# Attention in alternating steps with three banks for pieces and three for scores, the causal mask as a select of GpSimd, and the expert ranking's lane table in four parts

## The chip, the cores and the metric

One core of one Trainium2 chip. The metric is the device time of one execution in microseconds (us). TensorE (PE) multiplies, VectorE (DVE) and ScalarE (ACT) read PSUM and compute elementwise, GpSimd (POOL) works on SBUF alone, SyncE (SP) issues transfers.

## The reference, cut to what matters

A macaron layer on x of 8 x 1024 tokens, 512 wide: half a mixture of experts, causal attention, half the same mixture again.

```python
x = x + 0.5 * ffn(layernorm(x)); x = x + attn(layernorm(x)); x = x + 0.5 * ffn(layernorm(x))
# attn: 16 heads of 32, rotary tables, one softmax over keys
q, k, v = rope(x @ wq.T), rope(x @ wk.T), x @ wv.T
scores = where(triu(ones(t, t), k=1), -inf, q @ k.T * scale); y = (softmax(scores) @ v) @ wo.T
# ffn: 8 experts, two chosen per token, weights renormalised
out = sum over e of combine[:, e, None] * (x @ Wa[e] @ Wb[e])
```

## The kernel before

The program has three phases, one behind the other: `feed_forward`, `attention_phase`, `feed_forward`. Each feed-forward routes (logits), ranks (`rank_phase`) and runs the experts (`expert_phase`).

**Attention** goes by units: one batch `b` and one group `g` of four heads (GH = 4), 32 units. The work of four units overlaps. While unit u computes its softmax, PE also makes, for unit u+1, the row maxima; ACT and POOL split the rotated q and k of u+2 into a high and a low part; and at the end of u PE projects q and k of u+3, which DVE multiplies with the tables (`rope`) and POOL adds (`mix`). SP stores the parts to `rope_tmp` (`store_rope`) and, once the unit's last scores are done and all four stores have landed, issues six transfers that fill qs and ks of u+2 (`place`). qs and ks have two slots each.

A unit has twelve steps `STEPS` (qb, kt): 512 queries against 128 keys, with the queries before the keys left out (`first_query`), so widths of 512, 384, 256, 128 on the diagonal. Step t on PE: `scores` of step t+1 for two heads into two banks (`hp` 0), then for the other two; ACT takes exp of two heads at once into `probs` (`exps`); `weigh` multiplies `probs` with v and then with ones, four heads side by side in 32 columns each, into pv_bank and den_bank. On the eight steps with a diagonal block two bf16 matmuls per half (L1618) first write the mask into the bank and the scores are added. After step 3 ACT copies the sums away (`sums_copy`).

The softmax needs each query's maximum beforehand. It is made in 48 **pieces** per unit (`PIECES`, 12 per head, up to 512 keys): PE multiplies q and k into one of two banks (L1585), DVE takes the maximum (L1467 with the mask on the diagonal, L1470 without). `slot_pieces` spreads the 48 over the steps in proportion to their widths, and within a step over four slots: behind either half of the scores and behind either half of the weighing. At the end `row_max` negates, PE turns the result (L1590), ACT copies it (L1348) and a DMA from ACT's queue writes it as one more row of qs. The unit's first score waits for that row. DVE also inverts the denominators (`invert`, L1486): in steps 5 and 6 and at the end.

In a batch's first unit DVE also normalises the next batch's x: moments in steps 0 to 3, the inverse root in step 6 (L1427 to L1435), the scaling in steps 8 to 11; its transposes follow the unit. Behind a batch's last unit PE makes v of the next batch.

The first unit's pieces are made ahead of all units, 48 in a row.

**Ranking** gives each token pair a slot. DVE builds `in_tile` (64 x 91), `ids` (two tables, L751 and L752) and `in_lane` (64 x 128, L753), in bf16, and PE multiplies them in 64 matmuls (L779); from the result come the row numbers `s.idx`. Then the expert phase begins: POOL clears `xg` (L855), makes an identity, and issues the first gathers (L843).

In each engine's block the order of the code is the order of the work. The lines that set the order around the change:

```python
SLOTS = (0, 1, 4, 8, 12)
s_bank = [psum[:, 0:2], psum[:, 2:4]]
w_bank = [psum[:, 4], psum[:, 5]]
                    pe.wait_ge(mx_read, u.at(NP, c - 1))
                    pe.wait_ge(exp_done, u.at(2 * NS, 2 * t + hp - 1))
```

## Time and profile before

| what | us |
|---|---|
| median of three runs (lowest, highest) | 3679.4 (3674.96, 3681.76) |
| profiled execution, its own time | 3675.17 |
| its span | 3673.5 |
| PE, DVE, ACT, POOL busy | 3184.9, 2236.6, 1339.6, 976.5 |
| mean granted clock of PE, share of full speed | 0.92 |

Attention's steady part is the stretch from 790 to 2810. The rankings are at about 194 to 256 and 3220 to 3281. Busy times come from records of single instructions; matmuls overlap in a pipeline, so PE's busy share is higher than the share of its peak.

### The profile page before, as it was taken

To read this page: it belongs to the slowest core of one execution; us is meant where nothing else is said; L and a number is where in the kernel's file an instruction comes from. 1 tells how busy PE (TensorE), PEld (TensorE's weight loads), DVE (VectorE), ACT (ScalarE), POOL (GpSimd) and SP (SyncE) were. 2 spreads that over 40 slices of the span, in tenths; PEclk is the share of its full clock that TensorE was granted. 3 is DMA by queue.
4 is the path that set the end of the run, shared out by engine and by line. 5 is a ranking of instruction groups with operands and counts; after the bars stand their busy time and mean duration, and the time that the engine had idled before them with its cause. 6 is when DMAs were issued, how large, how long until landed. Compare 5 with 4: busy or idle time off the path is not lost. (4 is left out here: it accounts for less than half of the span.)

```text
span 3673.5 us, 55071 instructions
## 1 busy us (share of the span) xinstructions
PE 3184.9 (87%) x19930; PEld 2118.8 (58%) x19930; DVE 2236.6 (61%) x5503; ACT 1339.6 (36%) x2390; POOL 976.5 (27%) x926
## 2 busy tenths in 40 slices
PE   5629998689999999999999999999987777739998
PEld 3428888545555554554645545545543555628887
DVE  6766666466756656656567476576554444366665
ACT  5503333123434334344343343343334333303333
POOL 4324554212112212211211212112110332115554
PEclk7759999779999999999999999999999878859999
DMA  8723331534343433533534434335240644213331
GB/s 280 259 26 97 105 104 54 172 98 133 99 112 112 119 117 101 147 87 91 146 87 116 123 93 135 105 90 135 81 110 33 208 161 138 92 15 107 106 104 43
DMA packets 195909, 416.80 MB, mean 113 GB/s; under 512 B 39718, under 2 KB 48934, under 8 KB 195648
## 3 DMA queue, kind: packets, MB, share of 16 engines
q1 hardware_dynamic: 164992, 345.31, 32.0%
q0 software_dynamic: 29120, 67.45, 5.8%
q8 instruction: 168, 2.75, 0.3%
q10 hardware_dynamic: 1536, 0.53, 0.1%
q14 instruction: 93, 0.76, 0.1%
HBM read 267.27 MB, written 173.80 MB: 120 GB/s over the span
## 5 line engine op out<-in xcount | busy, mean ns | idle before, releaser
L1360 ACT ACTIVATE att_probs<-banks 128x1024 f32<-128x1024 f32 (+3 forms) x768 | 588.8, 813 | 851.6 <-PE banks L1621 849.8
L1467 DVE CUSTOM_DVE_ANT_0 banks<-banks,att_hide_k 128x128 f32<-128x128 f32 (+3 forms) x1024 | 496.1, 502 | 507.0 <-PE banks L1585 502.7
L1585 PE MATMUL banks<-att_ks,att_qs 96*128 96x512 f32 (+3 forms) x1536 | 546.9, 410 | 35.5 <-DVE att_mxp L1467 24.6
L1585 PEld LDWEIGHTS banks<-att_ks,att_qs 96*128 96x128 f32 x1536 | 280.7, 193 | 499.9 <-DVE att_mxp L1467 316.0
L1621 PE MATMUL banks<-att_qs,att_ks 97*128 97x512 f32 (+3 forms) x1536 | 431.3, 382 | 0.2 <-ACT att_probs L1360 0.2
L1470 DVE TENSOR_REDUCE att_mxp<-banks 128x1 f32<-128x512 f32 x512 | 352.0, 687 | 83.6 <-PE banks L1585 82.2
L1299 POOL TENSOR_TENSOR att_ra<-att_ra,att_roped_hi 128x512 fp32r<-128x512 f32 x128 | 160.9, 1277 | 815.8 <-ACT att_roped_hi L1341 815.8
L1641 PE MATMUL banks<-att_probs,att_v 128*32 128x512 f32 (+3 forms) x3072 | 342.2, 518 | 0.3 <-ACT att_acc L1368 0.3
L1641 PE MATMUL banks<-att_probs,att_ones 128*32 128x512 f32 (+3 forms) x3072 | 330.6, 502 | 0.0
L1305 POOL TENSOR_TENSOR att_acc<-att_acc,att_den 128x512 f32<-128x512 f32 x64 | 82.2, 1284 | 724.5 <-DVE att_den L1486 724.5
L1621 PEld LDWEIGHTS banks<-att_qs,att_ks 97*128 97x128 f32 x1536 | 256.8, 197 | 29.7 <-ACT att_probs L1360 16.5
L922 DVE SCALAR_TENSOR_TENSOR ffn_expert_hs<-banks,ffn_expert_xg,ffn_expert_hc 128x128 f32<-128x128 f32 x364 | 111.1, 346 | 231.9 <-ACT ffn_expert_hc L883 231.9
L1486 DVE RECIPROCAL att_den<-att_den 128x128 f32<-128x128 f32 x256 | 228.4, 924 | 31.1 <-ACT att_den L1367 31.1
L981 PE MATMUL banks<-ffn_wa,ffn_expert_xh 128*128 x1456 | 220.4, 294 | 1.5 <-ACT ffn_expert_xh L876 1.5
L883 ACT ACTIVATE ffn_expert_hc<-banks,ffn_expert_xg 128x128 f32<-128x128 f32 x364 | 113.8, 364 | 290.5 <-PE banks L988 290.5
L466 PE MATMUL banks<-ffn_route_wo,ffn_route_yh 128*128 128x512 f32 x256 | 116.7, 456 | 106.7 <-POOL ffn_route_yl L265 85.0
L1573 PE MATMUL banks<-att_xh,att_wqk 128*128 128x512 f32 x512 | 205.7, 402 | 2.4 <-DVE att_xl L1445 1.8
L988 PE MATMUL banks<-ffn_wa,ffn_expert_xl 128*128 x1456 | 188.0, 273 | 19.1 <-issue 19.1
L1618 PE MATMUL banks<-att_hide_q,att_ident_b 128*128 128x128 bf16 x1024 | 151.0, 231 | 61.3 <-DMA att_qs<-att_mrow 24.6
L1574 PE MATMUL banks<-att_xl,att_wqk 128*128 128x512 f32 x512 | 203.0, 396 | 0.0
L1575 PE MATMUL banks<-att_xh,att_wqk 128*128 128x512 f32 x512 | 202.9, 396 | 0.0
L843 POOL DMA_INDIRECT ffn_expert_xg<-x_rows,ffn_idx x182 | 187.1, 1028 | 59.3 <-issue 59.3
(224 smaller groups left out, 5658.6 us busy)
## 6 DMA issues: line engine op xcount, KB each, us to landing
att_qs<-rope_tmp SPq DMA_DIRECT2D x96, 512.0 KB, 6.9
att_ks<-rope_tmp SPq DMA_DIRECT2D x96, 512.0 KB, 13.5
ffn_route_x<-x SPq DMA_DIRECT2D x32, 1024.0 KB, 6.7
x_rows<-ffn_route_x SPq DMA_DIRECT2D x32, 1024.0 KB, 6.7
att_wqk<-weight_parts SPq DMA_DIRECT2D x32, 1024.0 KB, 5.4
rope_tmp<-att_roped_hi SPq DMA_DIRECT2D x64, 512.0 KB, 3.0
rope_tmp<-att_ra SPq DMA_DIRECT2D x64, 512.0 KB, 3.0
att_xt<-x SPq DMA_DIRECT2D x16, 1024.0 KB, 9.4
```

The source lines that it names most:

```text
L981: nc.tensor.matmul(bank[:, 2 * e * RANK:2 * (e + 1) * RANK], xh[:, t % 2, k], wa[:, bass.ds(off[e] + k * 2 * RANK, 2 * RANK)], start=e == ...
L988: mm = nc.tensor.matmul(bank[:, 2 * e * RANK:(2 * e + 1) * RANK], xl[:, t % 2, k], wa[:, bass.ds(off[e] + k * 2 * RANK, RANK)], start=Fals ...
L1360: nc.scalar.activation(probs[:, t % 2, 2 * hp:2 * hp + 2, first:QB], s_bank[hp][:, :, first:QB], ACT.Exp, scale=SCALE).then_inc(exp_done, 1)
L1467: nc.vector.tensor_tensor_reduce(out=bank, in0=bank, in1=hide_k[:, QB - (k1 - k0):], scale=1.0, scalar=-BIG, op0=ALU.add, op1=ALU.max, acc ...
L1470: nc.vector.tensor_reduce(out, bank, AX.X, ALU.max).then_inc(mx_read, 1)
L1486: ins = nc.vector.reciprocal(den[:, j, q], den[:, j, q])
L1573: nc.tensor.matmul(bank, wqk[:, r, 0, k], xh[:, k, t], start=k == 0, stop=False)
L1574: nc.tensor.matmul(bank, wqk[:, r, 0, k], xl[:, k, t], start=False, stop=False)
L1575: mm = nc.tensor.matmul(bank, wqk[:, r, 1, k], xh[:, k, t], start=False, stop=k == KT - 1)
L1585: nc.tensor.matmul(w_bank[c % 2][:, 0:k1 - k0], qs[0:3 * HD, u.g % 2, h, i * P:(i + 1) * P], ks[0:3 * HD, u.g % 2, h, k0:k1], start=True, ...
L1621: mm = nc.tensor.matmul(s_bank[hp][:, h % 2, first:QB], ks[0:3 * HD + 1, u.g % 2, h, kt * P:(kt + 1) * P], qs[0:3 * HD + 1, u.g % 2, h, qb ...
L1641: mm = nc.tensor.matmul(bank[rows, first:QB], w, probs[:, t % 2, h, first:QB], start=opening, stop=kt == (qb + 1) * QB // P - 1, skip_grou ...
```

## The change

In attention:

- The steps of the second query block alternate between a full block and a diagonal one.
- The eight banks are dealt out anew: three for scores, three for pieces (`RING = 3`), two for the sums. A score fills one bank, and exp works on one head instead of two. A score waits for the exp three scores back, a piece for the maximum three pieces back.
- The mask matmuls go. After the exps of a diagonal step POOL clears the block above the diagonal in `probs` with one `affine_select` over four heads, and the weighing waits for it.
- The slots are even, one ahead of each score; nothing stands between the two halves of a weighing.
- POOL's other work is spread: `mix` of the second half and the low parts of the first go behind step 3, the normalising of the first sums behind step 7, the last low parts behind step 9.

In the feed-forwards: ACT makes the first half of `ids` instead of DVE; `in_lane` is made in four parts, and the matmuls of a part start with it; `xg` and one identity live on from the ranking, and `xg` is cleared there.

```diff
+XG = 6
+    def keep_gathered(self, keep):
+        self.ident = keep("ident", [P, P], F32)
+        self.xg = keep("xg", [P, XG, ROW], F32)
...
+            nc.gpsimd.memset(s.xg[:], 0.0).then_inc(xg_zeroed, 1)
+            pool.wait_ge(xg_zeroed, 1)
...
+            act.wait_ge(consts_ready, 4)
+            act.wait_ge(tile_ready, 1)
+            nc.scalar.activation(ids[:, :, 0], in_tile[:], ACT.Copy, scale=own1[:]).then_inc(lane_id_ready, 1)
...
-            nc.vector.tensor_scalar(ids[:, :, 0], in_tile[:], own1[:], None, ALU.mult)
             nc.vector.tensor_tensor(ids[:, :, 1], in_tile[:], col_no[:].unsqueeze(2).to_broadcast([P, n, tiles]), ALU.mult)
-            nc.vector.tensor_tensor(in_lane[:], part[:, 0].unsqueeze(2).to_broadcast([P, n, P]),
-                                    lanes[:].unsqueeze(1).to_broadcast([P, n, P]), ALU.is_equal).then_inc(ids_ready, 1)
+            for c in range(CHUNKS):
+                own_cols = slice(c * n // CHUNKS, (c + 1) * n // CHUNKS)
...
             for j in range(n):
+                if j % (n // CHUNKS) == 0:
+                    pe.wait_ge(ids_ready, j // (n // CHUNKS) + 1)
...
-            nc.gpsimd.memset(xg[:], 0.0).then_inc(xg_zeroed, 1)
-            nc.gpsimd.memset(ident[:], 0.0).then_inc(zeroed, 1)
...
-STEPS = [(qb, kt) for qb in range(SEQ // QB) for kt in range((qb + 1) * QB // P)]
+NT = QB // P
+STEPS = [(0, kt) for kt in range(NT)] + [(1, kt) for pair in range(NT) for kt in (pair, NT + pair)]
...
-SLOTS = (0, 1, 4, 8, 12)
+SLOTS = (0, 1, 2, 3, 4)
+RING = 3
...
-        s_bank = [psum[:, 0:2], psum[:, 2:4]]
-        w_bank = [psum[:, 4], psum[:, 5]]
+        s_bank = [psum[:, i] for i in range(RING)]
+        w_bank = [psum[:, RING + i] for i in range(RING)]
...
+            def hide(u, t):
+                first = first_query(t)
+                block = probs[:, t % 2, :, first:first + P]
+                pool.wait_ge(exp_done, u.at(GH * NS, GH * t + GH))
+                nc.gpsimd.affine_select(out=block, in_=block, compare_op=ALU.is_ge, fill=0.0, base=0,
+                                        pattern=[[0, GH], [1, P]], channel_multiplier=-1).then_inc(hidden, 1)
...
+                for t in range(NS):
+                    if diagonal(t):
+                        hide(u, t)
+                    if t == NT - 1 and exists(u.plus(2)):
+                        mix(u.plus(2), 1)
+                        rope_los(u.plus(2), 0)
+                    if t == 7:
+                        normalise_y(u, 0)
+                    if t == 9 and exists(u.plus(2)):
+                        rope_los(u.plus(2), 1)
                 normalise_y(u, 1)
                 if exists(u.plus(3)):
-                    mix(u.plus(3))
+                    mix(u.plus(3), 0)
...
+                for h in range(GH):
+                    n = GH * t + h
+                    act.wait_ge(s_filled, u.at(GH * NS, n + 1))
+                    if h == 0 and t >= 2:
 
                         act.wait_ge(pv_done, u.at(NS, t - 1))
-                    nc.scalar.activation(probs[:, t % 2, 2 * hp:2 * hp + 2, first:QB], s_bank[hp][:, :, first:QB],
-                                         ACT.Exp, scale=SCALE).then_inc(exp_done, 1)
+                    nc.scalar.activation(probs[:, t % 2, h, first:QB], s_bank[n % RING][:, first:QB], ACT.Exp,
+                                         scale=SCALE).then_inc(exp_done, 1)
...
+                if c >= RING:
+                    pe.wait_ge(mx_read, u.at(NP, c - RING + 1))
...
+                if n >= RING:
 
+                    pe.wait_ge(exp_done, u.at(GH * NS, n - RING + 1))
...
-                diag = kt * P >= qb * QB
-                if diag:
-                    for i in range(2):
-                        nc.tensor.matmul(s_bank[hp][:, i, first:first + P], ident_b[:], hide_q[:], start=True, stop=False,
-                                         skip_group_check=True)
...
+                    for h in range(GH):
+                        pieces(u, t, h)
+                        if t + 1 < NS:
+                            score(u, t + 1, h)
                     weigh(u, t, pv_bank)
-                    pieces(u, t, 2)
                     weigh(u, t, den_bank)
-                    pieces(u, t, 3)
```

On PE, step 5 of a unit reads before as follows: `att_ks,att_qs` are pieces, `att_qs,att_ks` scores, `att_probs` the two halves of a weighing.

```order
L1621 MATMUL banks<-att_qs,att_ks 128x512 x4
L1585 MATMUL banks<-att_ks,att_qs 128x512 x2
L1641 MATMUL banks<-att_probs,att_v 32x512 x4
L1585 MATMUL banks<-att_ks,att_qs 128x128
L1585 MATMUL banks<-att_ks,att_qs 128x512
L1641 MATMUL banks<-att_probs,att_ones 32x512 x4
L1585 MATMUL banks<-att_ks,att_qs 128x256
L1585 MATMUL banks<-att_ks,att_qs 128x512
```

The same step of the change:

```order
L1615 MATMUL banks<-att_ks,att_qs 128x512
L1645 MATMUL banks<-att_qs,att_ks 128x512
L1615 MATMUL banks<-att_ks,att_qs 128x512
L1615 MATMUL banks<-att_ks,att_qs 128x128
L1645 MATMUL banks<-att_qs,att_ks 128x512
L1615 MATMUL banks<-att_ks,att_qs 128x512
L1645 MATMUL banks<-att_qs,att_ks 128x512
L1615 MATMUL banks<-att_ks,att_qs 128x256
L1615 MATMUL banks<-att_ks,att_qs 128x512
L1645 MATMUL banks<-att_qs,att_ks 128x512
L1666 MATMUL banks<-att_probs,att_v 32x512 x4
L1666 MATMUL banks<-att_probs,att_ones 32x512 x4
```

All six pieces now stand among the scores, and the weighing is in one.

On POOL, one unit before is low parts (L1299), normalising (L1305) and mix (L1292, L1293):

```order
L1299 TENSOR_TENSOR att_ra<-att_ra,att_roped_hi 128x512 x4
L1305 TENSOR_TENSOR att_acc<-att_acc,att_den 128x512 x2
L1292 TENSOR_TENSOR att_ra<-att_ra,att_rb 128x512
L1293 TENSOR_TENSOR att_ra<-att_ra,att_rb 128x512
L1292 TENSOR_TENSOR att_ra<-att_ra,att_rb 128x512
L1293 TENSOR_TENSOR att_ra<-att_ra,att_rb 128x512
```

One unit of the change on POOL:

```order
L1320 AFFINE_SELECT att_probs<-att_probs 128x4x128 x4
L1307 TENSOR_TENSOR att_ra<-att_ra,att_rb 128x512
L1308 TENSOR_TENSOR att_ra<-att_ra,att_rb 128x512
L1313 TENSOR_TENSOR att_ra<-att_ra,att_roped_hi 128x512 x2
L1320 AFFINE_SELECT att_probs<-att_probs 128x4x128 x2
L1326 TENSOR_TENSOR att_acc<-att_acc,att_den 128x512
L1320 AFFINE_SELECT att_probs<-att_probs 128x4x128
L1313 TENSOR_TENSOR att_ra<-att_ra,att_roped_hi 128x512 x2
L1320 AFFINE_SELECT att_probs<-att_probs 128x4x128
L1326 TENSOR_TENSOR att_acc<-att_acc,att_den 128x512
L1307 TENSOR_TENSOR att_ra<-att_ra,att_rb 128x512
L1308 TENSOR_TENSOR att_ra<-att_ra,att_rb 128x512
```

Eight selects (L1320) came in, and the rest moved between them.

## Rows read from the trace of the kernel before

**Rows 1.** Attention in one window: engines busy, clock, DMA share, GB/s.

```profile
790.00:2810.00 2020.00, 1925.16 (x12216) 1067.21 (x12213) 1269.89 (x3268) 779.68 (x1148) 374.54 (x296) 0.98 0.38 107
```

**Rows 2.** Timeline of PE, start of a unit: start, us, row, wait.

```profile
1492.50 0.28 PE L1618 MATMUL banks<-att_hide_q,att_ident_b 128*128 128x128 bf16 x2 [0.71 <-DMA att_qs<-att_mrow]
...
1495.96 1.06 PE L1641 MATMUL banks<-att_probs,att_v 128*32 128x512 f32 x8
...
1497.82 0.28 PE L1618 MATMUL banks<-att_hide_q,att_ident_b 128*128 128x128 bf16 x2
```

**Rows 3.** Timeline of PE, a full step.

```profile
1510.24 0.56 PE L1585 MATMUL banks<-att_ks,att_qs 96*128 96x256 f32 x2
1510.64 1.09 PE L1621 MATMUL banks<-att_qs,att_ks 97*128 97x512 f32 x4
1511.57 0.65 PE L1585 MATMUL banks<-att_ks,att_qs 96*128 96x512 f32 x2
...
1515.36 1.09 PE L1621 MATMUL banks<-att_qs,att_ks 97*128 97x512 f32 x4
```

**Rows 4.** Timeline, DVE picking up the piece of 1510.24.

```profile
1510.67 0.43 DVE L1467 CUSTOM_DVE_ANT_0 banks<-banks,att_hide_k 128x256 f32<-128x256 f32 x1 [0.37 <-PE banks L1585]
```

**Rows 5.** Groups of DVE in attention: count, busy us, mean ns, idle before.

```profile
L1470 DVE TENSOR_REDUCE att_mxp<-banks 128x1 f32<-128x512 f32 x494 | 339.6, 687 | 76.7 <-PE banks L1585 75.3
...
L1467 DVE CUSTOM_DVE_ANT_0 banks<-banks,att_hide_k 128x128 f32<-128x128 f32 x246 | 75.2, 306 | 295.5 <-PE banks L1585 292.2
```

**Rows 6.** Timeline of the DMA queue of SyncE, two units.

```profile
1477.12 1.28 SPq L1234 DMA_DIRECT2D att_qs<-rope_tmp  x3
...
1534.19 1.28 SPq L1234 DMA_DIRECT2D att_qs<-rope_tmp  x3
```

**Rows 7.** Timeline of PE, scores of a masked step.

```profile
1520.26 0.29 PE L1618 MATMUL banks<-att_hide_q,att_ident_b 128*128 128x128 bf16 x2
...
1521.54 0.62 PE L1585 MATMUL banks<-att_ks,att_qs 96*128 96x512 f32 x2
```

**Rows 8.** Groups of ScalarE in attention, two shapes of exp.

```profile
L1360 ACT ACTIVATE att_probs<-banks 128x1024 f32<-128x1024 f32 x370 | 360.3, 1029 | 428.2 <-PE banks L1621 428.1
...
L1360 ACT ACTIVATE att_probs<-banks 128x512 f32<-128x512 f32 x124 | 67.3, 595 | 124.9 <-PE banks L1621 124.9
```

**Rows 9.** Groups of GpSimd: a select of 128 columns.

```profile
L858 POOL TENSOR_SCALAR_AFFINE_SELECT ffn_expert_ident<-ffn_expert_ident 128x128 f32<-128x128 f32 x2 | 0.6, 292 | 0.3
```

**Rows 10.** Timeline, the gap in a batch's first unit.

```profile
1602.23 1.28 POOL L1305 TENSOR_TENSOR att_acc<-att_acc,att_den 128x512 f32<-128x512 f32 x1 [0.97 <-DVE att_den L1486]
1602.24 1.28 DVE L1429 TENSOR_TENSOR att_newton<-att_rstd 128x8 f32<-128x8 f32 x1
...
1604.98 0.33 PE L1585 MATMUL banks<-att_ks,att_qs 96*128 96x128 f32 x1 [1.62 <-DVE att_mxp L1467]
```

**Rows 11.** Windows around that gap.

```profile
1600.00:1610.00 10.00, 8.16 (x41) 4.54 (x42) 7.14 (x21) 2.81 (x4) 2.53 (x3) 0.85 0.35 131
1610.00:1620.00 10.00, 9.83 (x63) 3.94 (x66) 6.47 (x20) 2.37 (x5) 0.00 (x0) 0.81 0.01 2
```

**Rows 12.** DMA issues of the whole run: count, KB, us to landing.

```profile
rope_tmp<-att_ra SPq DMA_DIRECT2D x64, 512.0 KB, 3.0
```

**Rows 13.** Instructions of the piece line in the prologue.

```profile
L1585 PE MATMUL banks<-att_ks,att_qs x48: 327/580/796, 720.4 to 753.7; 96*128 96x512 f32 x24, 96*128 96x128 f32 x8, 96*128 96x256 f32 x8, 96*128 96x384 f32 x8
```

**Rows 14.** Timeline of the first ranking and its first gather.

```profile
231.17 1.74 DVE L751 TENSOR_SCALAR ffn_rank_ids<-ffn_rank_in_tile,ffn_rank_own 128x5824 bf16<-128x5824 bf16 x1
...
238.96 8.68 DVE L753 TENSOR_TENSOR ffn_rank_in_lane<-ffn_rank_part,ffn_rank_lanes 128x8192 bf16<-128x8192 f32 x1
...
247.69 7.28 PE L779 MATMUL banks<-ffn_rank_ids,ffn_rank_in_lane 128*128 128x182 bf16 x64 [26.18 <-DVE ffn_rank_in_lane L753]
...
256.80 2.68 POOL L855 MEMSET ffn_expert_xg<- 128x3096 f32 x1 [56.54 <-POOLq L536]
...
260.62 1.19 POOL L843 DMA_INDIRECT ffn_expert_xg<-x_rows,ffn_idx  x1 [0.57 <-issue]
```

More of the change, by code:

```diff
@@ L534, in rank_phase @@
     n, tiles = s.n, s.tiles
-    PB = 4
+    PB, CHUNKS = 4, 4
     with ExitStack() as ctx:
@@ L1061, in first_query, with diagonal @@
     return max(kt * P - qb * QB, 0)
+def diagonal(t):
+    qb, kt = STEPS[t]
+    return kt * P >= qb * QB
+DIAGONALS = [t for t in range(NS) if diagonal(t)]
 def slot_pieces(t, slot):
@@ L1272, in _ @@
             nc.gpsimd.memset(ident[:], 0.0).then_inc(zeroed, 1)
[L1273 removed]
             nc.gpsimd.memset(hide_k[:], 0.0).then_inc(zeroed, 1)
[L1275 removed]
             nc.gpsimd.memset(ones[:], 1.0).then_inc(y_stored[0], 1)
             nc.gpsimd.memset(eps_col[:], LN_EPS).then_inc(y_stored[1], 1)
[L1279 to L1282 removed]
+            pool.wait_ge(zeroed, 2)
@@ new lines, in rope_los @@
+            def rope_los(u, f):
+                for r in range(2):
+                    pool.wait_ge(rope_hi, u.at(4, 2 * f + r + 1))
+                    nc.gpsimd.tensor_tensor(ra[:, f, r].bitcast(F32R), ra[:, f, r], roped_hi[:, r].bitcast(F32),
+                                            ALU.subtract).then_inc(rope_lo, 1)
+            def hide(u, t):
[4 more added lines that the diff above has]
+                                        pattern=[[0, GH], [1, P]], channel_multiplier=-1).then_inc(hidden, 1)
@@ L1463, in piece_max @@
                 dve.wait_ge(mx_filled, u.at(NP, c + 1))
-                bank, out = w_bank[c % 2][:, 0:k1 - k0], mxp[:, h, c % len(PIECES):c % len(PIECES) + 1]
+                bank, out = w_bank[c % RING][:, 0:k1 - k0], mxp[:, h, c % len(PIECES):c % len(PIECES) + 1]
                 if k1 == (i + 1) * P:
@@ L1651, in body @@
                     pe.wait_ge(xl_ready, u.b * ST + 2 * ST)
-                scores(u, 0, 0)
-                scores(u, 0, 1)
+                for h in range(GH):
+                    score(u, 0, h)
                 for t in range(NS):
-                    if t + 1 < NS:
-                        scores(u, t + 1, 0)
-                    pieces(u, t, 0)
-                    if t + 1 < NS:
-                        scores(u, t + 1, 1)
-                    pieces(u, t, 1)
+                    for h in range(GH):
+                        pieces(u, t, h)
+                        if t + 1 < NS:
+                            score(u, t + 1, h)
                     weigh(u, t, pv_bank)
-                    pieces(u, t, 2)
                     weigh(u, t, den_bank)
-                    pieces(u, t, 3)
                 if exists(u.plus(3)):
```

116 lines of the change are left out of this document (47 added, 69 removed).

## The prediction

> **What bounds the kernel now.** I read the page first, then the stages by windows. Attention holds 2020 of the 3673.5 us, and TensorE (PE) is recorded busy for 1925 of them at a mean clock of 0.98 [rows 1]. That looks like an engine with nothing to give, so the next view was the timeline of PE inside one unit (one batch, four heads). A matmul's record runs from issue to drain, so I measure from the start of one row to the start of the next. The unit starts at 1492.50 and its first weighing at 1495.96: 3.46 us for sixteen short matmuls. A weighing of 512 queries, values and ones back to back, takes 1495.96 to 1497.82 = 1.86 us [rows 2]. In a full step, four scores take 1510.64 to 1511.57, the start of the row under them: 0.93, or 0.23 each. With the weighing of 1.86 and six pieces of about 0.19 (0.23 for the wide ones, less for narrow ones) that would be 3.9 us. Scores to scores take 1510.64 to 1515.36 = 4.72 us [rows 3]. The missing 0.8 us sits in the pieces: pairs of them stand between the halves of a weighing and share two banks, and a bank is free only when VectorE (DVE) has read it. A piece that starts on PE at 1510.24 [rows 3] is picked up by DVE at 1510.67 [rows 4], 0.43 later. DVE records 0.69 for 512 columns and 0.31 for 128 [rows 5]; a head has four reductions of 512 and eight masked ones, two of each width from 128 to 512, so the mean is (4 x 0.69 + 8 x 0.50)/12 = 0.56, less about 0.08 by which neighbours overlap: 0.49. Two banks allow a piece every (0.43 + 0.49 + 0.19)/2 = 0.55 at best, and less often when pieces come in bursts.
>
> From one unit to the next another bound takes over. SyncE issues the six transfers that fill the next qs and ks when a unit's last scores are through, at 1477.12 [rows 6]; the row of maxima lands behind them on the same DMA engines, and PE waits 0.71 us for it, until 1492.50 [rows 2]. That is 15.4 us from issue to start, whatever PE does in between. Only what shortens the stretch from a unit's start to that issue, 1492.50 to 1534.19 [rows 6] or 41.7 us, shortens such a unit.
>
> **The change, part by part.** *Mask matmuls.* On eight of the twelve steps 8 bf16 matmuls go. With them, scores of 512 columns take 1520.26 to 1521.54 = 1.28 us [rows 7], without them 0.93: 0.35 per such step, some 2.5 us of PE per unit.
>
> *Order and piece banks.* In a full step pieces and scores now alternate, then comes the whole weighing. At its start all three piece banks are free, as DVE had the 1.86 us of the weighing. Pieces 1 to 3 go at 0, 0.42 and 0.61; DVE starts at 0.43 and has read them at about 1.05, 1.5 and 2.0; so pieces 4 to 6 go at 1.1, 1.6 and 2.1, and the last score ends at 2.5. With 1.86 that makes 4.4 (4.72 before). DVE then sets the step, not PE's 3.9.
>
> *Scores in three banks.* Exp now works on one head. It records 1.03 for 1024 columns and 0.60 for 512 [rows 8], less the overlap about 0.5: four cost 2.0 for 1.9, and ScalarE has slack. Score 4 of a step waits for exp 1 of the same step, which is through 0.45 + 0.6 after score 1: before the last piece. At a unit's start nothing covers this: exps start at 0.5, 1.0, 1.5, 2.0, the fourth ends at 2.6, then comes the select.
>
> *GpSimd's select.* It keeps or clears 4 x 128 values per partition. The nearest rows are a select of 128 columns at 0.29 [rows 9] and a two-input operation on 512 at 1.28 [rows 10]. Bounds 0.3 to 1.3; I take 0.7, between one and four of the first, as its fixed part is paid once. Weighing 0 then starts at 3.4 (3.46 before). On the other masked steps the weighing comes 2 us or more after the last exp, save on the last step, with 0.5 to spare beyond the select. Mix, the low parts and the normalising are queued among the selects on GpSimd; it is busy 375 of 2020 us [rows 1]. The last low part leaves it about 4.0 us after weighing 8 begins and its store lands 3.0 later [rows 12]; the last score of the unit comes at about 7 as well. So the six transfers are issued when they could be, but only just.
>
> *Sum over a unit.* Start to weighing 0: 3.4. Weighing to weighing 3.1, 2.6, 2.6, 3.1 in the first half, where exps and the den/acc copies set the pace; then 4.4, 4.55, 4.3, 3.9, 3.5, 3.45 to the last score, and 0.25 to the issue. That is 39.2 against 41.7: 2.5 us, in 31 units 78. Where PE has the batch's V or turns behind the unit, the transfers don't bind and the shorter tail (0.45) counts too, in 15 units: 7. Together 85.
>
> *First unit of a batch.* PE waits 1.62 us at 1604.98 [rows 10] and the clock averages 0.85 and 0.81 over 20 us [rows 11]; at the lower level PE does half as much, so 1.5 + 1.9 = 3.4 us are lost with it. DVE was in the inverse root: an operation on 8 columns took 1.28 us, as long as GpSimd's normalising that began with it [rows 10]. The change puts that normalising behind the select of step 7, and the third bank covers more of DVE's absence. I take back 3.5 of the 5.0 us in seven units: 25. The Trainium skill ("SBUF — State Buffer", Who interferes with whom) says that a DVE operation with two SBUF inputs and a GpSimd instruction that reads SBUF exclude each other for a whole instruction; the row agrees. By that rule the eight selects of a unit could block few DVE operations, since a piece's maximum reads PSUM and at most one SBUF input.
>
> *Clock at a unit's start.* New are 3.4 us with about 1.65 of matmuls, after a wait for the row that grows from 0.71 to about 1.1. The mean of 0.98 [rows 1] makes some 80 us at the lower level, of which the seven gaps account for 7 x 6.8 = 48; the rest lies in about ten short spells of 3.4. I expect such a spell, 1.7 lost, at 16 more starts: 27 lost (0 to 50).
>
> *Pieces of the first unit.* 48 pieces with nothing between start from 720.4 to 753.7 with two banks, 0.70 apart [rows 13]. With three, DVE sets 0.49: 10 saved.
>
> *Ranking.* DVE loses L751, 1.74; ScalarE does it in about 5 us, at the rate of [rows 8], under the operation of about 6.2 that DVE has next (it ends where L753 starts). Four parts of in_lane cost 0.2 more. 64 matmuls of 7.28 used to follow the 8.68 of in_lane [rows 14]; now 48 lie under it and the last 16, 1.85, behind: 5.4 less. With DVE's 1.5 that is 6.9; for both phases I take 13. The clearing of xg, at 256.80, and ident's leave the path to the first gather at 260.62 [rows 14]: 3.3 earlier, twice, 6.5.
>
> Sum: 85 + 25 - 27 + 10 + 13 + 6.5 = 112. The profiled execution took 3675.2 us beside its span of 3673.5, 4 below the median of 3679.4 and within the spread of the three runs. 3675.2 - 112 = 3563.
>
> **Rivals.** (a) *The rope chain holds the next unit.* Were the select 1.3 and the DMA slower, rope would be stored 1.3 after the last score, the six transfers would go that much later, and a unit would gain 1.2 instead of 2.5: 31 x 1.3 = 40, 3603. For it: both ends are level in my sum, and [rows 6] show that nothing absorbs a late issue. Against: GpSimd is mostly idle.
> (b) *More is got back.* If the clock falls no oftener and the batches' first units get their whole 5.0 us: 3563 - 27 - 10 = 3526; a wait-free step 5 and 6 would make it 3515.
> (c) *Slower: the select.* It has no cover before weighing 0, 0.5 at the last step, and 1.3, 1.5, 1.7 at three others. At 3.1 us instead of 0.7 a unit loses 2.4 + 1.9 + 1.1 + 0.9 + 0.7 = 7.0, in all 224: 3787. It decides from about 2.2 us, where a unit loses the 3.5 that the rest gains. For it: GpSimd's other operations are slow, and no select on 4 x 128 stands in the trace. Against: 0.29 for 128.
> (d) *The third bank buys nothing,* because DVE's pieces and its inverses set the steps already: then masks and order give about 1 us per unit, with the ranking's 20: 3625.
>
> **How the numbers follow.** Forecast 0.50 (3530 to 3595), (a) 0.17, (b) 0.17, (c) 0.08, (d) 0.08. The range 3505 to 3630 takes in (a), (b) and (d) and leaves out (c) and the far ends. A difference under 0.2% can't be told from none here. Faster by more: 0.92. Within: 0.01, and slower: 0.07, both of (c).
>
> **What would show it.** Weighing to weighing about 4.4 in full steps; a select of 0.6 to 0.8; the first weighing 3.4 after a unit's first score; 39.2 from there to the six transfers; PE's wait for the row at 1.1 or more; more spells at the lower clock at the starts; the gap in a batch's first unit under 1 us; the ids some 7 us sooner. I am wrong if the select is above 1.3, if scores wait for exps within full steps, or if the transfers go out well after the last score.

## The result, and the profile after

The changed kernel takes 3583.4 us in the median of four runs (3578.9 to 3593.4), the kernel before 3680.1 of four (3675.0 to 3681.8). The ratio is 0.9745, 95% interval 0.9726 to 0.9764: 94 us less. The forecast was 3563, 112 below the profiled execution of before. The profiled execution took 3578.9 beside a span of 3576.9; against the span before, 3673.5, that is 96.6 us less. It is this difference that is taken apart here. Times inside a unit count weighings from 0.

The window of attention, against [rows 1] (PE, PEld, DVE, ACT, POOL busy, then the clock):

```profile
790.00:2710.00 1920.00, 1818.49 (x11048) 1036.21 (x11048) 1207.66 (x3204) 844.78 (x1852) 527.28 (x537) 0.97 0.40 113
```

ScalarE (ACT) is busier (exps of one head), GpSimd (POOL) too (selects), TensorE (PE) has lost the mask matmuls, and the clock stands at 0.97 for 0.98.

The start of a unit on PE, against [rows 2], and GpSimd's select in it:

```profile
1447.79 0.97 PE L1645 MATMUL banks<-att_qs,att_ks 97*128 97x512 f32 x3 [0.40 <-DMA att_qs<-att_mrow]
1448.97 2.29 PE L1645 MATMUL banks<-att_qs,att_ks 97*128 97x512 f32 x5 [0.22 <-ACT att_probs L1390]
1451.24 1.06 PE L1666 MATMUL banks<-att_probs,att_v 128*32 128x512 f32 x8
```

```profile
1450.46 0.63 POOL L1320 TENSOR_SCALAR_AFFINE_SELECT att_probs<-att_probs 128x512 f32<-128x512 f32 x1 [3.53 <-ACT att_probs L1390]
```

The first weighing comes 3.45 after the first score (3.4 forecast, 3.46 before). The select takes 0.63 (0.7 forecast), and all 256 of them have a mean of 634 ns. The wait for the row of maxima is 0.40, not 1.1.

A full step on PE, from weighing 5 to weighing 6, against [rows 3]:

```profile
1467.88 1.06 PE L1666 MATMUL banks<-att_probs,att_v 128*32 128x512 f32 x8
1468.76 1.04 PE L1666 MATMUL banks<-att_probs,att_ones 128*32 128x512 f32 x8
1469.73 0.44 PE L1615 MATMUL banks<-att_ks,att_qs 96*128 96x384 f32 x1
...
1471.43 0.39 PE L1615 MATMUL banks<-att_ks,att_qs 96*128 96x256 f32 x1
1472.10 0.44 PE L1615 MATMUL banks<-att_ks,att_qs 96*128 96x384 f32 x1 [0.28 <-DVE att_mxp L1497]
1472.38 0.34 PE L1645 MATMUL banks<-att_qs,att_ks 97*128 97x384 f32 x1
1472.65 1.06 PE L1666 MATMUL banks<-att_probs,att_v 128*32 128x512 f32 x8
```

From weighing to weighing that is 4.77, forecast 4.55. The fifth and sixth piece leave 0.67 apart, because VectorE (DVE) has not read their banks: three wide pieces stand close together ahead of them.

The issue of the six transfers, against [rows 6], after the last score at 1487.37:

```profile
1487.67 0.32 SPq L1255 DMA_DIRECT2D att_qs<-rope_tmp  x1
```

That is 39.88 after the start, forecast 39.2, before 41.7: this unit gives 1.8 and not 2.5.

The gap in a batch's first unit on PE, against [rows 10], and the clock around it, against [rows 11]:

```profile
1557.18 0.50 PE L1615 MATMUL banks<-att_ks,att_qs 96*128 96x512 f32 x1 [1.60 <-DVE att_mxp L1497]
```

```profile
1550.00:1560.00 10.00, 8.12 (x52) 3.82 (x51) 8.62 (x25) 5.03 (x10) 1.92 (x2) 1.00 0.14 52
1560.00:1570.00 10.00, 9.58 (x68) 4.72 (x71) 10.00 (x30) 4.62 (x12) 4.08 (x4) 1.00 0.22 81
```

The wait is as long as before, 1.60 for 1.62, where a gap under 1 us was expected. What changed is the clock behind it: 1.00 and 1.00, before 0.85 and 0.81.

The ranking, against [rows 14]:

```profile
237.29 8.89 DVE L771 TENSOR_TENSOR ffn_rank_in_lane<-ffn_rank_part,ffn_rank_lanes 128x2048 bf16<-128x2048 f32 x4
239.72 7.98 PE L800 MATMUL banks<-ffn_rank_ids,ffn_rank_in_lane 128*128 128x182 bf16 x64 [18.23 <-DVE ffn_rank_in_lane L771]
247.73 0.35 DVE L777 COPY ffn_rank_found<-banks 128x182 f32<-128x182 f32 x1 [1.36 <-PE banks L800]
250.36 1.19 POOL L860 DMA_INDIRECT ffn_xg<-x_rows,ffn_idx  x1 [47.51 <-SPq L813]
```

The ids are found 7.3 earlier (255.01 before) and the first gather leaves 10.3 earlier.

**Where the 96.6 us are.** The first unit starts 20.2 earlier (769.14 to 748.89). The stretch from there to the last unit's start is 70.6 shorter. What follows the last unit's start is 5.7 shorter: the second ranking and gather give 9.6, the last unit takes back 3.8 (all rounded).

### The profile page after: what moved, and what is told of

It reads as the page before. It is cut to its first block and busy times, and to the rows that moved or that the text cites. A ratio compares the mean times of both kernels' runs of the same rounds, so it can differ in the third digit from the quotient of the medians.

```text
span 3576.9 us, 54303 instructions
## 1 busy us (share of the span) xinstructions
PE 3102.8 (87%) x18906; PEld 2097.5 (59%) x18906; DVE 2191.0 (61%) x5507; ACT 1435.5 (40%) x3160; POOL 1137.8 (32%) x1174
## 5 line engine op out<-in xcount | busy, mean ns | idle before, releaser
L1390 ACT ACTIVATE att_probs<-banks 128x512 f32<-128x512 f32 (+3 forms) x1536 | 675.2, 500 | 717.3 <-PE banks L1645 713.2
L1615 PE MATMUL banks<-att_ks,att_qs 96*128 96x512 f32 (+3 forms) x1536 | 569.0, 405 | 49.4 <-DVE att_mxp L1497 34.7
L1645 PE MATMUL banks<-att_qs,att_ks 97*128 97x512 f32 (+3 forms) x1536 | 535.1, 378 | 52.5 <-DMA att_qs<-att_mrow 24.6
L1320 POOL TENSOR_SCALAR_AFFINE_SELECT att_probs<-att_probs 128x512 f32<-128x512 f32 x256 | 162.4, 634 | 1142.5 <-ACT att_probs L1390 1142.5
L1645 PEld LDWEIGHTS banks<-att_qs,att_ks 97*128 97x128 f32 x1536 | 289.9, 194 | 164.9 <-ACT att_probs L1390 78.0
L933 DVE SCALAR_TENSOR_TENSOR ffn_expert_hs<-banks,ffn_xg,ffn_expert_hc 128x128 f32<-128x128 f32 x364 | 111.4, 347 | 230.4 <-ACT ffn_expert_hc L894 230.3
L860 POOL DMA_INDIRECT ffn_xg<-x_rows,ffn_idx x182 | 187.4, 1030 | 153.2 <-SPq L813 94.9
L894 ACT ACTIVATE ffn_expert_hc<-banks,ffn_xg 128x128 f32<-128x128 f32 x364 | 113.7, 363 | 289.2 <-PE banks L999 289.2
L1666 PEld LDWEIGHTS banks<-att_probs,att_ones 128*32 128x32 f32 x3072 | 102.6, 114 | 166.0 <-issue 155.0
L999 PEld LDWEIGHTS banks<-ffn_wa,ffn_expert_xl 128*128 128x128 f32 x1456 | 180.0, 193 | 23.0 <-issue 23.0
```

Source lines behind the costliest of these rows:

```text
L999: mm = nc.tensor.matmul(bank[:, 2 * e * RANK:(2 * e + 1) * RANK], xl[:, t % 2, k], wa[:, bass.ds(off[e] + k * 2 * RANK, RANK)], start=Fals ...
L1390: nc.scalar.activation(probs[:, t % 2, h, first:QB], s_bank[n % RING][:, first:QB], ACT.Exp, scale=SCALE).then_inc(exp_done, 1)
L1615: nc.tensor.matmul(w_bank[c % RING][:, 0:k1 - k0], qs[0:3 * HD, u.g % 2, h, i * P:(i + 1) * P], ks[0:3 * HD, u.g % 2, h, k0:k1], start=Tru ...
L1645: nc.tensor.matmul(s_bank[n % RING][:, first:QB], ks[0:3 * HD + 1, u.g % 2, h, kt * P:(kt + 1) * P], qs[0:3 * HD + 1, u.g % 2, h, qb * QB ...
L1666: mm = nc.tensor.matmul(bank[rows, first:QB], w, probs[:, t % 2, h, first:QB], start=opening, stop=kt == (qb + 1) * QB // P - 1, skip_grou ...
```

## The experiments

"Unit" is the time from the first score to the last in a unit that the clock left alone. "Lower clock" is the time at the lower level of TensorE's granted clock, from the first unit's start to the last one's. The first units of the batches are left out. In experiments 2 and 4 the clock left none of the others alone, and "unit" there is the shortest of them, with a spell at the lower level inside; in experiments 3, 5 and 6 it rests on one or two units.

| kernel | median us | ratio to before (95%) | unit | lower clock |
|---|---|---|---|---|
| before | 3680.1 | 1 | 41.3 | 99 |
| changed | 3583.4 | 0.9745 (0.9726 to 0.9764) | 39.6 | 104 |
| 1 ranking and gather only | 3654.2 | 0.9939 (0.9925 to 0.9952) | 41.3 | 109 |
| 2 two piece banks | 3849.7 | 1.0472 (1.0451 to 1.0493) | 48.3 | 283 |
| 3 select twice | 3621.9 | 0.9846 (0.9832 to 0.9859) | 40.3 | 175 |
| 4 pieces inside the weighing | 3655.4 | 0.9937 (0.9923 to 0.9950) | 41.6 | 152 |
| 5 pieces spread | 3559.1 | 0.9672 (0.9658 to 0.9685) | 38.3 | 133 |
| 6 spread, two at the start | 3553.9 | 0.9662 (0.9646 to 0.9677) | 37.9 | 130 |
| 7 inversions later | 3589.1 | 0.9749 (0.9735 to 0.9763) | 40.0 | 109 |
| 8 masks back | 3642.7 | 0.9902 (0.9887 to 0.9918) | 41.0 | 114 |
| 9 spread further | 3548.9 | 0.9645 (0.9632 to 0.9658) | 37.6 | 152 |
| 10 filler at the start | 3564.5 | 0.9693 (0.9680 to 0.9706) | 39.6 | 49 |
| 11 normalising first | 3590.1 | 0.9774 (0.9757 to 0.9790) | 40.0 | 114 |
| 12 spread and filler | 3525.4 | 0.9595 (0.9575 to 0.9616) | 37.6 | 75 |

Differences to the changed kernel are taken below from the ratios, times 3680: a hundredth is 37 us.

**1. Ranking and gather only.** All of the diff in the feed-forwards, with attention as it was; its core is this.

```diff
-            nc.vector.tensor_scalar(ids[:, :, 0], in_tile[:], own1[:], None, ALU.mult)
+            nc.scalar.activation(ids[:, :, 0], in_tile[:], ACT.Copy, scale=own1[:]).then_inc(lane_id_ready, 1)
```

> The kernel before with only the ranking and gather part of the change (ScalarE makes the lane ids, in_lane in four parts, xg and ident made early), attention untouched. All theories expect the same: the prediction's terms 13 + 6.5 = 19.5 us, 20.4 by the changed trace (first unit's start 20.2 earlier, of which 10 are the pieces; so 10.2 per ranking, two rankings). Time about 3660, ratio 0.9945. If it gains under 10, the change's attention is worth more than I count, and my split of the 96 us is wrong.

The ratio gives 22 us (18 to 28), the spans 21.0: 13.1 ahead of the first unit, 11.0 behind the last unit's start, and 3.2 lost between, where attention is the same and 10 us more stand at the lower clock. The terms 13 + 6.5 were right to a few us.

**2. Two piece banks.**

```diff
-                if c >= RING:
-                    pe.wait_ge(mx_read, u.at(NP, c - RING + 1))
-                nc.tensor.matmul(w_bank[c % RING][:, 0:k1 - k0], ...
+                if c >= 2:
+                    pe.wait_ge(mx_read, u.at(NP, c - 1))
+                nc.tensor.matmul(w_bank[c % 2][:, 0:k1 - k0], ...
```

> The changed kernel with the third piece bank undone (pieces alternate between two banks; the third stands idle). Theory A (VectorE's reductions of the pieces set steps 4 to 6, and that is where 0.7 us per unit of the forecast went): with two banks a piece can be written every 0.55 at best and the weighing no longer leaves three free banks, so a full step grows by 0.3 to 0.5 us, five or six such steps per unit, 2 us per unit, 60 us in all: about 3645. The first unit's 48 pieces alone cost 8 to 10 of it. Theory B (the ring of three score banks against four heads sets the steps): the pieces' banks are worth nothing but those 10: about 3593.

Measured: 3850, 268 above the changed kernel, over four times what theory A said, and slower than before. The first unit starts 7.2 later, which is the third bank's share in the prologue (10 forecast). A unit takes 48.3, a lower-clock spell included. Timeline of PE in a full step:

```profile
1859.28 0.33 PE L1615 MATMUL banks<-att_ks,att_qs 96*128 96x128 f32 x1 [0.37 <-DVE att_mxp L1497]
...
1860.39 0.28 PE L1615 MATMUL banks<-att_ks,att_qs 96*128 96x256 f32 x1
1861.44 0.50 PE L1615 MATMUL banks<-att_ks,att_qs 96*128 96x512 f32 x1 [0.76 <-DVE att_mxp L1500]
```

and the piece matmuls of the whole run (count, busy, mean ns, idle before and its causes):

```profile
L1615 PE MATMUL banks<-att_ks,att_qs 96*128 96x512 f32 (+3 forms) x1536 | 623.7, 428 | 169.6 <-DVE att_mxp L1497 81.9 <-DVE att_mxp L1500 76.3 <-DVE att_rb L1489 2.6
```

170 us of waits for banks; the kernel before has 35.5 in its row of the same form, with two banks as well, but with pieces between the halves of a weighing. The clock is down too, 283 us at the lower level for 104. How the 268 divide between waits and clock was not taken apart. So the change without its third bank for pieces is a loss: the new order needs it. The rival that the third bank buys nothing is refuted.

**3. The select twice.**

```diff
-                nc.gpsimd.affine_select(out=block, in_=block, ...).then_inc(hidden, 1)
+                for _ in range(2):
+                    nc.gpsimd.affine_select(out=block, in_=block, ...).then_inc(hidden, 1)
+                    pool.wait_ge(hidden, u.at(2 * len(DIAGONALS), 2 * DIAGONALS.index(t) + _ + 1))
```

> The changed kernel with GpSimd's select issued twice in a row (the second changes nothing), 0.63 us more each time, the weighing waits for the second. Theory A: the select is on the path only at the unit's start (0.65 us) and in the last step (0.15 beyond its cover): 0.8 us x 32 = 26, about 3609, the other six hidden behind pieces and scores. Rival C (the select is what holds the weighings in steps 4 to 7, so that the shortfall is its): 0.63 us on eight steps, 5 us per unit, 160 in all: about 3745. In between: the three steps with 1.3 to 1.7 us of cover turn out to have less, up to 2 us per unit, 3650.

37 us slower. In a unit that the clock left alone every interval between weighings is as in the changed kernel to 0.01 us; only the start of a unit is longer, 4.15 for 3.45:

```profile
1658.21 2.29 PE L1647 MATMUL banks<-att_qs,att_ks 97*128 97x512 f32 x5 [0.22 <-ACT att_probs L1392]
1661.18 1.08 PE L1668 MATMUL banks<-att_probs,att_v 128*32 128x512 f32 x4 [0.68 <-ACT att_probs L1392]
```

The last step hides it too (the interval that ends with weighing 11 stays at 2.52). That is 0.70 x 32 = 22 us; the rest goes with 71 us more at the lower clock, which falls at the start of 30 units for 23. A select in the other seven masked steps was free here even at twice the length.

**4. Pieces inside the weighing.** The obvious cure for DVE's idle time during a weighing.

```diff
-SLOTS = (0, 1, 2, 3, 4)
+SLOTS = (0, 1, 2, 3, 4, 6)
                     weigh(u, t, pv_bank)
+                    pieces(u, t, GH)
                     weigh(u, t, den_bank)
```

> The changed kernel with two of the six pieces of a full step moved between the two halves of the weighing (values, then pieces, then ones), four still alternating with the scores. Theory A: VectorE then has work while TensorE weighs and the pieces ahead of the scores find free banks; a full step falls from 4.7 towards TensorE's own 3.9 to 4.0, some 0.5 us in five steps, 2.5 us per unit, 31 units: 75 us, about 3510. Theory B (scores wait for exps, not for pieces): the step stays, and the start of a unit does not change: 3575 to 3590.

Both theories missed: 71 us slower. Two full steps did fall (to weighing 6 from 4.77 to 4.30, to weighing 5 from 4.68 to 4.53), but others rose (2.61 to 3.18, 3.87 to 4.64, 3.59 to 4.21), and the last pieces of a unit now stand inside its last weighing, so that the way from the last score to the next unit is 1.1 longer. Timeline of PE, a step of 384 queries:

```profile
1477.54 0.85 PE L1666 MATMUL banks<-att_probs,att_v 128*32 128x384 f32 x8
1478.32 0.50 PE L1615 MATMUL banks<-att_ks,att_qs 96*128 96x512 f32 x1
1478.75 0.85 PE L1666 MATMUL banks<-att_probs,att_ones 128*32 128x384 f32 x8
1479.54 0.50 PE L1615 MATMUL banks<-att_ks,att_qs 96*128 96x512 f32 x1
```

and the same weighing in the changed kernel:

```profile
1454.42 0.85 PE L1666 MATMUL banks<-att_probs,att_v 128*32 128x384 f32 x8
1455.09 0.83 PE L1666 MATMUL banks<-att_probs,att_ones 128*32 128x384 f32 x8
1455.85 0.50 PE L1615 MATMUL banks<-att_ks,att_qs 96*128 96x512 f32 x1
```

Unbroken it takes 1.43 (1454.42 to 1455.85). Broken by one piece it takes 2.00 (1477.54 to 1479.54), where the piece should add 0.23: 0.34 us go in changing from tiles of 32 columns to the whole array and back. With weighings of 128 and 256 queries it is the same: 1.14 and 1.57 broken, 0.57 and 1.00 unbroken. The Trainium skill ("TensorEngine Tiling (Array Packing)", Key Properties) says that switching the tiling mode drains TensorE; the rows agree with a loss at each interruption. Nothing in my prediction had a price for it. The kernel before broke its weighings too. Timeline of PE there, a weighing of 256 queries:

```profile
1534.20 0.64 PE L1641 MATMUL banks<-att_probs,att_v 128*32 128x256 f32 x8
1534.77 0.50 PE L1585 MATMUL banks<-att_ks,att_qs 96*128 96x512 f32 x1
1535.20 0.64 PE L1641 MATMUL banks<-att_probs,att_ones 128*32 128x256 f32 x8
1535.77 0.78 PE L1585 MATMUL banks<-att_ks,att_qs 96*128 96x384 f32 x2
```

That is 1.57 again. Nine weighings of a unit stood so; at 0.34 each I estimate 3.1 us of PE per unit that the change frees, more than the 1.8 by which a unit got shorter. An experiment that takes this alone was not run.

**5 and 6. Pieces spread.** The count per step was written out.

```diff
+QUOTA = (0, 5, 5, 4, 4, 5, 4, 4, 5, 5, 5, 2)    # 6: (2, 4, 5, 4, 4, 5, 4, 4, 5, 4, 5, 2)
-    lo, hi = ((sum(widths[:t]) * SLOTS[-1] + widths[t] * s) * NP // total for s in SLOTS[slot:slot + 2])
+    before, own, total = sum(QUOTA[:t]), QUOTA[t], SLOTS[-1]
+    lo, hi = (before + own * s // total for s in SLOTS[slot:slot + 2])
```

> The changed kernel with the 48 pieces spread over the steps by hand, 0 5 5 4 4 5 4 4 5 5 5 2 instead of 0 4.5 3 1.5 6 6 6 4.5 6 3 6 1.5: fewer in steps 4 to 6, more in the first half, where exps set the pace. Order within a step unchanged. Theory A (VectorE's reductions set steps 4 to 6): the intervals that now take 3.55, 4.68 and 4.77 fall by 0.5 to 0.7 each, the first half grows by at most 0.5 in all; 1.2 us per unit net, 37 in all: about 3546. Theory B (exps and the ring of score banks set them): pieces are only filler, steps 4 to 6 keep their time within 0.2, the others grow by what they get: 3583 to 3600.

> As the spread one, but two pieces stand in step 0, ahead of the last score before the first weighing (that score waits for the fifth exp anyway): 2 4 5 4 4 5 4 4 5 4 5 2. If TensorE is idle there for want of exps, they are free and take 0.2 us each from later steps, and the start of a unit has more work in it: start to first weighing stays 3.45, another 0.4 us per unit less, 12 us below the spread kernel, and no more half-clock spells at the starts: about 3535. Rival: the first piece waits for VectorE's reading of the rope banks and delays the weighing by up to 0.5: 15 above the spread kernel.

27 and 31 us faster than the changed kernel. In experiment 5 the intervals that end with weighings 4, 5 and 6 went from 3.55, 4.68 and 4.77 to 2.94, 4.19 and 3.82 with 4, 5 and 4 pieces instead of 6 each: 0.31, 0.49 and 0.48 per piece, against 0.2 of PE. The last two are DVE's rate, 0.49 a piece in the prediction. But the first half took back 1.4 us, not 0.5 (0.42, 0.77 and 0.23 in the intervals that end with weighings 1 to 3), so exps alone do not set the pace there; what does was not separated. Two pieces at the start were about free (start to first weighing 3.45), yet the unit's gain of 0.4 shows only in part: 0.0010 of ratio, inside the intervals. The time at the lower clock did not fall, against my expectation.

**7. Inversions later.**

```diff
-                            if t in (5, 6) and slot in (1, 3):
+                            if t in (7, 8) and slot in (1, 3):
```

> The changed kernel with the four inversions of the first half's sums in steps 7 and 8 instead of 5 and 6 (GpSimd's normalising moves from step 7 to 9). Theory A: steps 5 and 6 lose 0.94 us of VectorE's work between pieces, of which 0.3 to 0.5 was on the path (4.77 to 4.4, and 3.86 to 3.8); steps 7 and 8 grow by up to 0.3: net 0 to 0.4 per unit, 3571 to 3583. Theory B: no step changes, 3583.

No difference that can be told (0.9749 and 0.9745), and the interval that ends with weighing 6 still takes 4.77. Timelines of DVE and of PE in it:

```profile
2453.80 0.57 DVE L1497 CUSTOM_DVE_ANT_0 banks<-banks,att_hide_k 128x384 f32<-128x384 f32 x1 [1.56 <-PE banks L1615]
...
2454.28 0.69 DVE L1500 TENSOR_REDUCE att_mxp<-banks 128x1 f32<-128x512 f32 x1
2454.89 0.69 DVE L1497 CUSTOM_DVE_ANT_0 banks<-banks,att_hide_k 128x512 f32<-128x512 f32 x1
```

```profile
2455.69 0.44 PE L1615 MATMUL banks<-att_ks,att_qs 96*128 96x384 f32 x1 [0.28 <-DVE att_mxp L1497]
```

DVE is idle for 1.56 us while PE weighs, and PE waits 0.28 for DVE later in the same step. The inversions had filled that idle time. Not DVE's load sets the step but that its pieces come in a bunch of six. My reading before this run, that the inversions cost 0.3 to 0.5 in this step, falls. Where they went they do cost: the interval that ends with weighing 8 takes 4.28 for 3.90.

**8. Masks back.** The mask matmuls ahead of each score of a masked step, no select.

```diff
-                    if diagonal(t):
-                        pe.wait_ge(hidden, u.at(len(DIAGONALS), DIAGONALS.index(t) + 1))
+                if diagonal(t):
+                    nc.tensor.matmul(s_bank[n % RING][:, first:first + P], ident_b[:], hide_q[:], start=True, stop=False,
+                                     skip_group_check=True)
```

> The changed kernel with the mask matmuls (one of 128 columns per head on the eight masked steps) and without GpSimd's select. The prediction priced them at 0.35 us per masked step, 2.5 to 2.8 per unit. Theory A: in the steps of the first half exps set the pace and hide them, at the start the select's 0.63 goes and 0.2 to 0.35 comes; only steps 5, 7, 9 (and the tail) pay the full 0.35 on TensorE: about 1 us per unit, 30 in all, 3613. If they cost the full 2.5 net: 3660. If the select cost as much as they did: 3583.

58 us slower. A unit takes 41.0 for 39.6, so of the 2.5 us that the prediction gave for the masks on PE the change nets 1.4. But 34 of the 62 us between the first unit's start and the last unit's lie in the first units of the batches. Timelines of GpSimd and DVE there:

```profile
1576.04 1.29 POOL L1333 TENSOR_TENSOR att_acc<-att_acc,att_den 128x512 f32<-128x512 f32 x1 [21.38 <-DVE att_den L1521]
1577.29 2.48 POOL L1320 TENSOR_TENSOR att_ra<-att_ra,att_roped_hi 128x512 fp32r<-128x512 f32 x2
```

```profile
1576.06 1.29 DVE L1464 TENSOR_TENSOR att_newton<-att_rstd 128x8 f32<-128x8 f32 x1
1577.38 1.19 DVE L1466 SCALAR_TENSOR_TENSOR att_newton<-att_mv,att_newton 128x8 f32<-128x8 f32 x1
1578.60 1.19 DVE L1468 TENSOR_SCALAR att_newton<-att_newton 128x8 f32<-128x8 f32 x1
1579.83 0.17 DVE L1470 TENSOR_TENSOR att_rstd<-att_rstd,att_newton 128x8 f32<-128x8 f32 x1
```

Each operation of DVE on 8 columns lasts as long as the GpSimd operation beside it, three in a row, and takes 0.17 once GpSimd is done. PE waits:

```profile
1580.84 0.80 PE L1620 MATMUL banks<-att_ks,att_qs 96*128 96x512 f32 x1 [3.49 <-DVE att_mxp L1502]
```

Without selects GpSimd runs the normalising and the low parts back to back, and both meet the inverse root. The Trainium skill ("SBUF — State Buffer", Who interferes with whom) says that the ports which DVE and GpSimd share are locked for a whole instruction by whoever comes first; the rows agree. In the changed kernel GpSimd waits for the exps of steps 7 and 9 before the selects that stand in its queue, the low parts begin 8.5 us after the normalising, and only one operation is hit:

```profile
1554.42 1.28 POOL L1326 TENSOR_TENSOR att_acc<-att_acc,att_den 128x512 f32<-128x512 f32 x1 [0.94 <-DVE att_den L1516]
```

```profile
1554.43 1.29 DVE L1459 TENSOR_TENSOR att_newton<-att_rstd 128x8 f32<-128x8 f32 x1
1555.76 0.17 DVE L1461 SCALAR_TENSOR_TENSOR att_newton<-att_mv,att_newton 128x8 f32<-128x8 f32 x1
```

**9. Spread further.**

```diff
-QUOTA = (2, 4, 5, 4, 4, 5, 4, 4, 5, 4, 5, 2)
+QUOTA = (3, 4, 3, 4, 4, 4, 4, 5, 5, 5, 5, 2)
```

> The spread kernel with pieces 3 4 3 4 4 4 4 5 5 5 5 2 instead of 2 4 5 4 4 5 4 4 5 4 5 2. By what the two spread kernels measured, a piece costs VectorE's 0.48 us from the fifth of a full step on (4.77 to 3.82 for two) and TensorE's 0.2 below: steps 2 and 5 give back 0.9 and 0.4, steps 7 and 9 take 0.5 together, the start nothing: 0.7 us per unit, 22 in all, about 3532. If instead the pieces of the first half cost only TensorE's share, step 2 gives 0.4 and the sum is nothing: 3550 to 3555.

37 below the changed kernel, 6 below kernel 6, inside the intervals. The interval to weighing 6 has no wait left in it, 3.63 with four pieces. A unit falls by 0.35, half of what the pricing said: step 2 gave 1.0, but three pieces at the start cost 0.5, and the fifth piece of step 7 cost 0.6.

Timeline of PE, that interval:

```profile
2411.31 1.07 PE L1668 MATMUL banks<-att_probs,att_v 128*32 128x512 f32 x8
...
2414.67 0.34 PE L1647 MATMUL banks<-att_qs,att_ks 97*128 97x384 f32 x1
2414.94 1.07 PE L1668 MATMUL banks<-att_probs,att_v 128*32 128x512 f32 x8
```

**10. Filler at the start.** Matmuls whose results nobody reads.

```diff
+            def filler(u):
+                if exists(u.plus(3)):
+                    nc.tensor.matmul(w_bank[2], qs[0:3 * HD, u.g % 2, 0, 0:P], ks[0:3 * HD, u.g % 2, 0, 0:QB],
+                                     start=True, stop=True)
```

> The changed kernel with six matmuls per unit that nobody reads (a piece of 512 columns into the idle third bank), two ahead of the first score, while the row of maxima is awaited, and one ahead of each score of step 1, where TensorE waits for exps: 1.4 us of work in a stretch that has 1.65 us of matmuls in 3.45. Theory (the half-clock spells at the starts come of that idle stretch): most of the 18 spells there go, about 0.9 us each: 12 to 16 us less, 3568 to 3571, with a unit's start at 3.45 as before. Rival (the spells have another cause): as many spells, and the filler costs up to 0.3 us per unit: 3583 to 3592.

19 us faster, with the same work and more. Ten us from the starts of two units, first in the changed kernel, then with the filler (the clock is the column after POOL):

```profile
1525.00:1535.00 10.00, 9.45 (x49) 3.71 (x50) 2.52 (x10) 6.11 (x15) 1.90 (x3) 0.83 0.14 52
1591.00:1601.00 10.00, 9.73 (x54) 4.47 (x54) 2.22 (x9) 6.22 (x15) 1.90 (x3) 0.83 0.14 52
```

```profile
1522.00:1532.00 10.00, 9.78 (x76) 5.31 (x75) 4.26 (x14) 6.83 (x18) 2.15 (x4) 1.00 0.15 54
1588.00:1598.00 10.00, 9.77 (x73) 5.37 (x76) 3.15 (x12) 6.83 (x18) 2.01 (x4) 1.00 0.15 54
```

Here the clock stays at its upper level. It falls at the start of 6 units, in the changed kernel of 23, and the time at the lower level halves, from 104 to 49 us; a unit that the clock leaves alone is as long as without the filler. The theory stands: the starts lose their clock because PE is idle there. In the gap of a batch's first unit nothing was filled; the wait is 1.6 again, and the clock falls behind it in four of seven.

**11. Normalising first.**

```diff
                     if t == 7:
                         normalise_y(u, 0)
                     if diagonal(t):
                         hide(u, t)
```

> The changed kernel with GpSimd's normalising ahead of the select of step 7, not behind it. The prediction said that this place, behind the select, and the third bank take 3.5 of 5.0 us of the gap in a batch's first unit, where the normalising meets the inverse root on VectorE. If the place does it: the gap of 5.66 at step 6 to 7 of these units returns towards 8.3, 2.6 us x 7 = 18, and the select of step 7 comes 1.3 later in all units (hidden): 3601. If the third bank did it: 3583.

11 us slower, with intervals that overlap a little. The interval with the gap goes from 5.66 to 6.05, not to 8.3 (PE's wait from 1.60 to 1.98), and the step after it loses up to 1.5 where the clock falls, in five of seven. In all other units that interval grows by 0.4 too, because the select comes later. So the place behind the select does not explain the 8.3 of the kernel before.

**12. Spread and filler.** 9 and 10 joined, five fillers for six.

> The two that gained, joined: pieces 3 4 3 4 4 4 4 5 5 5 5 2, and five unread matmuls at a unit's start (two ahead of the first score, one ahead of each of the next step's first three; the last of these has the pieces of step 0 ahead of it). If the two causes are separate (VectorE's rate per piece from the fifth on; TensorE's idle start and its clock), their gains add: 34.5 and 19 below the changed kernel's 3583, about 3530. If the spread had already put enough work at the start, or if the filler pushes the pieces of step 0 into the weighing, no better than the spread alone: 3549.

3525.4, 55 below the changed kernel, where the two gains measured alone make 37 + 19 = 56: the two causes are separate. It beats both kernels, by 4.05% (3.84 to 4.25) and, by the ratios, 1.5%.

## Why the forecast came out, and where it didn't

**The unit, forecast 2.5 us, measured 1.8.** This term failed in size, and it carries the largest miss: 0.7 x 31 = 22 us. The start (3.4, measured 3.45) and the steps of the first half (3.1, 2.6, 2.6; measured 3.18, 2.61, 2.62) were right. The next three, 3.1, 4.4 and 4.55, took 3.55, 4.68 and 4.77; the seventh, 4.3, took 3.87. The rest was right to 0.1. I had priced pieces at a mean of 0.49 and counted the three banks as free once per weighing. In fact wide pieces of 0.69 stand together, and six of them in a bunch wait for DVE although it idles in the weighing [experiments 5, 7 and 9]. The change of tiling, 0.34 for one interruption, was missing on both sides of the sum. So a size that came near is in part luck: an unpriced gain (3.1 by estimate, experiment 4) and unpriced waits stand against each other. The reason that I gave for slow steps in rival (d), inverses among the pieces, is refuted for the step to weighing 6 by experiment 7.

**Masks and select.** Their signs were right: the select takes 0.63 and stands in the path only at the start. Undoing this part alone lengthens a unit by 1.4 [experiment 8], so order and banks together add little to the 1.8. I wrote that 8 mask matmuls go per step; there are four (1024 in 32 units of eight such steps), and as the price came from the rows, the sum is untouched. The rival that the select makes it slower rested on its taking 3.1 us. Doubled to about 1.3 us it costs 0.70 a unit, at the start alone [experiment 3]; a select of 3.1 was not tried, so my 7.0 a unit stays open.

**First unit of a batch, 3.5 of 5.0 to be taken back, seven times: 25.** This term failed in its mechanism. I meant to shorten the gap by moving GpSimd's normalising and by a third bank. The gap is not shorter: PE waits 1.58 to 1.60 in all seven, before 1.62 to 1.65, and the normalising still meets the inverse root, at 1554.42 as at 1602.23 [rows 10]. What went is the clock's share: the kernel before stands 3.4 or 6.8 us at the lower level behind each of the seven gaps, 37.5 in all, the changed one behind a single gap, 3.4. The amount is smaller too. I had read one gap, of 5.0 us, and taken it seven times; over the seven the two intervals exceed those of the other units by 4.4 on average, in the changed kernel by 1.9. That is 2.5 back, 18 in all. Why the clock no longer falls there is open, and that it didn't is partly luck: behind the same wait of 1.6 it falls four times of seven in experiment 10, and six of seven in experiment 1, whose attention is the old one. That the selects keep GpSimd's low parts away [experiment 8] avoids a worse gap, one of 3.49, but the kernel before did not have that one: there too one operation was hit.

**Clock at the starts, forecast 27 lost.** The cause was right [experiment 10], the size half: 23 units start with a spell at the lower level for 13 before, 10 more and not 16. The stretches from a unit's start to weighing 3 exceed their undisturbed length by 38 us in 31 units, before by 25: 13 lost. The whole time at the lower level barely moved, 104 us for 99, since the gaps gave back what the starts took. PE's wait for the row didn't grow (24.6 us in all before and after, 0.40 at 1447.79).

**Prologue, ranking, gather.** The third bank's share in the prologue is 7.2 for 10 (experiment 2), ranking and gather are 22.6 for 19.5: 13.0 ahead of the first unit and 9.6 behind the last. The tails from a unit's last score to the next unit give 8 for 7.

**Not in the sum at all:** the last unit has no pieces. Nothing then covers the ring of three score banks, and it takes 3.8 longer. Part of that is the clock, 12.4 us at the lower level for 6.8; with 5.7 to 6.8, as in experiments 7, 10 and 11, it takes 33.7 to 34.3, which is 1 to 2 us longer than the 32.6 before. Timeline of PE in it:

```profile
2725.34 0.49 PE L1645 MATMUL banks<-att_qs,att_ks 97*128 97x512 f32 x1 [0.96 <-ACT att_probs L1390]
```

**The rivals.** (a) In 22 of the first 30 units the transfers leave 0.3 us after the last score. In the other eight the last store lands late and they leave 0.4 to 2.0 after it, so "only just" was right; but the next unit starts no later for it (15.19 behind the last score at 1432.60, 15.3 to 15.7 in most others). With the select doubled they leave 0.6 to 0.7 after in most units. The rope chain does not hold the units. (b) "More is got back" needed a clock that falls no oftener and free steps 5 and 6; experiment 12 shows that much of both was to be had, at 3525, but by other edits.

## What to carry to other kernels

Where one engine fills banks for a slower reader, cost the burst and not the mean: count how many stand together, and what the reader does while none come. Look for where the reader idles before adding a bank or moving its other work. When an edit takes work off TensorE, so that it waits, look at the granted clock behind the wait: here unread matmuls were worth 19 us. And when a gap seems to have gone, read the wait and the clock apart: here the clock's loss went and the wait stayed.
